# A routed expert layer whose block outputs are scattered plainly into four places per row, in place of accumulated into two sums

### Which function is being tuned?

```python
w_group = ...  # top 2 of 4 groups, masked and normalised
w_exp = ...    # top 2 of 4 experts in each group, likewise
tw = (w_group[:, :, None] * w_exp * SCALE).reshape(N, E)
out = jnp.zeros_like(xf)
for e in range(E):
    h = jax.nn.silu(xf @ W1[e]) * (xf @ W3[e])
    out = out + tw[:, e:e + 1] * (h @ W2[e])
...
h = h + out
```

### Which lines change?

Every row of the result gets K = 4 places in a DRAM table `yk` (2 KB per row), one for each choice, and one block's scatter writes each of its rows to the place of that choice, without an addition. No two scatters write the same place, so the wait for the scatter before last goes. `yk` is cleared by eight DMAs near the start (each row of 2 KB, where `acc1` had 512 B). The lists now carry two numbers for each slot, the row and the choice: the one-hot codes are multiplied by both, on GpSimd for the first list (`spread_first`) and on VectorE for the second (`over_rows`, three passes in place of one, now behind block 1 and not block 0), the list matmuls have twice the columns, and three small passes in `save_list` make the scatter's index `to`. The residual is kept in `h2tab` and loaded during the blocks. At the end the four places of each row are loaded (four DMAs of 2 KB pieces in place of eight of 512 B pieces), and three passes for each quarter add them and the residual, in place of one. `slot_over` has a buffer of its own.

```diff
-    k[:, KD_TOK:KD_TOK + NT] = RT * np.arange(NT)[None, :] + p[:, None] + 1
+    b, m, t = np.unravel_index(np.arange(B * K * TB), (B, K, TB))
+    k[:, KD_TOK:KD_TOK + B * K * TB] = RT * (b * TB + t)[None, :] + p[:, None] + 1
+    k[:, KD_K:KD_K + B * K * TB] = m
+    k[:, KD_LANE:KD_LANE + NB] = np.arange(NB) % K
...
-            sp.dma_start(x2tab[C:ROWS, :], blank[:, 0:XW]).then_inc(s["tab_in"], 16)
-            sp.dma_start(acc[0][C:ROWS, :], blank[:, 0:D]).then_inc(s["acc_in"], 16)
-            sp.dma_start(acc[1].rearrange("r n -> (r n)").rearrange("(p a c) -> p a c", p=128, c=XW + 4),
-                         blank[:, :].unsqueeze(1).to_broadcast([128, ROWS // (XW + 4), XW + 4])).then_inc(s["acc_in"], 16)
+            sp.dma_start(x2tab[1 + C:ROWS, :], blank[:, 0:XW]).then_inc(s["tab_in"], 16)
+            sp.dma_start(x2tab[0:1, :], blank[0:1, 0:XW]).then_inc(s["tab_in"], 16)
+            sp.dma_start(h2tab[C:C + 64, :], blank[0:64, 0:D]).then_inc(s["h2_in"], 16)
+            of = yk_dram.rearrange("(t k) n -> t (k n)", k=K)
+            for i in range(8):
+                sp.dma_start(of[1 + i * 140:1 + (i + 1) * 140, :], blank[0:70, :].unsqueeze(1).to_broadcast([70, 2, K * D]))\
+                    .then_inc(s["yk_clear"], 16)
             sp.dma_start(ids_wide[:, :], d["ids"].rearrange("b l -> (b l)").partition_broadcast(WROWS)).then_inc(s["idswide_in"], 16)
...
 
-            def load_sums(q, a, buf, arrived):
+            def windows(table, width, b, first, n):
+                return bass.AP(table.tensor, table.offset + (b * CB + first * FPW * V) * width, [[width, WROWS], [FPW * V * width, n], [1, width]])
+
+            sp.wait_ge(s["list2_done"], 1)
+            for b in range(B):
+                sp.dma_start(yr[:, b * NWIN:(b + 1) * NWIN, :], windows(h2tab, D, b, 0, NWIN)).then_inc(s["yr_in"], 16)
+
+            for i in range(4):
+                sp.wait_ge(y_out[i], 16 * (NB // 4))
+            for q in range(4):
                 b, w = divmod(q, 2)
-                rows = bass.AP(acc[a].tensor, (b * CB + w * TPW * FPW * V) * D, [[D, WROWS], [FPW * V * D, TPW], [1, D]])
-                sp.dma_start(buf[:, q * TPW:(q + 1) * TPW, :], rows).then_inc(arrived[q], 16)
-
-            for a in range(2):
-                sp.wait_ge(y_out[a], 16 * (NB // 2))
-            for q in range(4):
-                load_sums(q, 0, ya, ya_in)
-                load_sums(q, 1, yb, yb_in)
+                sp.dma_start(yk[:, q * TPW:(q + 1) * TPW, :, :].rearrange("p w k n -> p w (k n)"),
+                             windows(of[1:ROWS, :], K * D, b, w * TPW, TPW)).then_inc(yk_in[q], 16)
...
+            def spread_first(b):
+
+                n = K * TB
+                at = slice(b * n, (b + 1) * n)
+                code = slot_first[:, at, E:2 * E]
+                pool.wait_ge(s["code_ready"], b + 1)
+                pool.tensor_tensor(slot_first[:, at, 0:E], code,
+                                   kd[0:RT, KD_TOK + b * n:KD_TOK + (b + 1) * n].unsqueeze(2).to_broadcast([RT, n, E]), ALU.mult)\
+                    .then_inc(s["tok_ready"], 1)
+                pool.wait_ge(s["tok_ready"], b + 1)
+                pool.tensor_tensor(code, code,
+                                   kd[0:RT, KD_K + b * n:KD_K + (b + 1) * n].unsqueeze(2).to_broadcast([RT, n, E]), ALU.mult)\
+                    .then_inc(s["first_ready"], 1)
+
+            spread_first(0)
+            spread_first(1)
+
...
                 pool.wait_ge(s["yg_ready"], b + 1)
-                if b >= 2:
-                    pool.wait_ge(y_out[b % 2], 16 * (b // 2))
-                pool.indirect_dma_start(acc[b % 2], bass.IndirectOffsetOnAxis(idx[:, b:b + 1], 0), yg[:, b % 4, :], None,
-                                        compute_op=ALU.add).then_inc(y_out[b % 2], 16)
+                pool.indirect_dma_start(yk_dram, bass.IndirectOffsetOnAxis(to[:, b:b + 1], 0), yg[:, b % 4, :], None)\
+                    .then_inc(y_out[b % 4], 16)
 
             pool.wait_ge(s["idx_ready"], 1)
-            pool.wait_ge(s["tab_in"], 16 * 5)
+            pool.wait_ge(s["tab_in"], 16 * 6)
             for b in range(NG8):
                 gather(b)
-            pool.wait_ge(s["acc_in"], 16 * 4)
+            pool.wait_ge(s["yk_clear"], 16 * 8)
+            pool.wait_ge(s["to_ready"], 1)
             for b in range(NB):
+                if b == E:
+                    pool.wait_ge(s["to_ready"], 2)
                 scatter(b)
...
-                    last = mm(ps[:, 7, 0:E], slot_rows[:, i, :], slot_first[:, i, :], start=i == 0, stop=i == NT * K - 1)
+                    last = mm(ps[:, 7, 0:2 * E], slot_rows[:, i, :], slot_first[:, i, :], start=i == 0, stop=i == NT * K - 1)
...
-                    last = mm(ps[:, 7, 64:64 + NO], slot_rows[:, i, :], slot_over[:, i, :], start=i == 0, stop=i == NT * K - 1)
+                    last = mm(ps[:, 7, 64:64 + 2 * NO], slot_rows[:, i, :], slot_over[:, i, :], start=i == 0, stop=i == NT * K - 1)
...
-                dve.tensor_tensor(slot_first[:, b * n:(b + 1) * n, :], batch_of[:, b, :].unsqueeze(2).to_broadcast([RT, n, E]),
+                dve.tensor_tensor(slot_first[:, b * n:(b + 1) * n, E:2 * E], batch_of[:, b, :].unsqueeze(2).to_broadcast([RT, n, E]),
                                   kd[0:RT, KD_FIRST:KD_FIRST + E].unsqueeze(1).to_broadcast([RT, n, E]),
-                                  ALU.is_equal).then_inc(s["first_ready"], 1)
+                                  ALU.is_equal).then_inc(s["code_ready"], 1)
                 dve.wait_ge(s["masks_set"], 4)
                 for i in range(n):
-                    t = b * TB + i % TB
-                    dve.tensor_scalar(slot_rows[:, b * n + i, :], slot_at[:, :], slot_of[:, b, i:i + 1], kd[0:RT, KD_TOK + t:KD_TOK + t + 1],
-                                      ALU.is_equal, ALU.mult).then_inc(s["rows_ready"], 1)
+                    dve.tensor_scalar(slot_rows[:, b * n + i, :], slot_at[:, :], slot_of[:, b, i:i + 1], None, ALU.is_equal)\
+                       .then_inc(s["rows_ready"], 1)
 
             def save_list(at, n, arrived, ready, empty, first):
 
+                of = slice(first, first + n)
                 dve.wait_ge(s[arrived], 1)
-                link(dve.tensor_scalar(empty[:, :], ps[:, 7, at:at + n], 0.0, kd[:, KD_TRASH:KD_TRASH + 1], ALU.is_equal, ALU.mult))
-                dve.scalar_tensor_tensor(out=idx[:, first:first + n], in0=ps[:, 7, at:at + n], scalar=-1.0, in1=empty[:, :],
-                                         op0=ALU.add, op1=ALU.add).then_inc(s[ready], 1)
+                link(dve.tensor_scalar(empty[:, :], ps[:, 7, at:at + n], 0.0, None, ALU.is_equal))
+                dve.scalar_tensor_tensor(out=idx[:, of], in0=empty[:, :], scalar=kd[:, KD_TRASH:KD_TRASH + 1],
+                                         in1=ps[:, 7, at:at + n], op0=ALU.mult, op1=ALU.add).then_inc(s[ready], 1)
+                link(dve.tensor_tensor(lane[:, of], empty[:, :], kd[:, KD_LANE + first:KD_LANE + first + n], ALU.mult))
+                link(dve.tensor_tensor(lane[:, of], lane[:, of], ps[:, 7, at + n:at + 2 * n], ALU.add))
+                dve.wait_ge(s[ready], 1)
+                dve.scalar_tensor_tensor(out=to[:, of], in0=idx[:, of], scalar=float(K), in1=lane[:, of],
+                                         op0=ALU.mult, op1=ALU.add).then_inc(s["to_ready"], 1)
...
-                dve.tensor_tensor(slot_over[:, :, :], batch_of[:, :, :].rearrange("p b i -> p (b i)").unsqueeze(2).to_broadcast([RT, n, NO]),
-                                  code[0:RT, :].unsqueeze(1).to_broadcast([RT, n, NO]), ALU.is_equal).then_inc(s["over_ready"], 1)
+                match = slot_over[:, :, NO:2 * NO]
+                link(dve.tensor_tensor(match, batch_of[:, :, :].rearrange("p b i -> p (b i)").unsqueeze(2).to_broadcast([RT, n, NO]),
+                                       code[0:RT, :].unsqueeze(1).to_broadcast([RT, n, NO]), ALU.is_equal))
+                link(dve.tensor_tensor(slot_over[:, :, 0:NO], match,
+                                       kd[0:RT, KD_TOK:KD_TOK + n].unsqueeze(2).to_broadcast([RT, n, NO]), ALU.mult))
+                dve.tensor_tensor(match, match, kd[0:RT, KD_K:KD_K + n].unsqueeze(2).to_broadcast([RT, n, NO]), ALU.mult)\
+                   .then_inc(s["over_ready"], 1)
...
-                    dve.wait_ge(y_out[b % 2], 16 * ((b - 4) // 2 + 1))
+                    dve.wait_ge(y_out[b % 4], 16 * (b // 4))
...
+                if b == 1:
+                    over_rows()
                 if b == 0:
-                    over_rows()
-                if b == 1:
                     over_experts()
...
-                dve.wait_ge(ya_in[q], 16)
-                dve.wait_ge(yb_in[q], 16)
-                dve.tensor_tensor(ya[:, q * TPW:(q + 1) * TPW, :], ya[:, q * TPW:(q + 1) * TPW, :], yb[:, q * TPW:(q + 1) * TPW, :],
-                                  ALU.add).then_inc(s["ys_ready"], 1)
+                ws = slice(q * TPW, (q + 1) * TPW)
```

(66 more changed lines are left out.)

### What does the profiler show before the change?

One profiled execution on the slowest core, in us unless ns is written; L12 is line 12 of the kernel. 1 busy time (PEld: TensorE's weight loads), 2 busy tenths in 40 slices (PEclk: granted clock), 3 DMA queues, 4 the chain that ended last, 5 costly groups with the idle time before them and its releaser, 6 DMA issues.

```text
span 295.1 us, 5744 instructions
## 1 busy us (share of the span) xinstructions
PE 232.4 (79%) x1900; PEld 216.2 (73%) x1900; DVE 178.7 (61%) x574; ACT 128.8 (44%) x250; POOL 164.3 (56%) x178
## 2 busy tenths in 40 slices
PE   3648988999843156599999999998989898983085
PEld 1548857999743123599999999998979898972084
DVE  3559499999899999363333366664656455433032
ACT  3634585787722000132233376665656564640011
POOL 1291510376750001758878878787787787867300
PEclk9999999999975555599999999999999999997558
DMA  7727600841117999203323323323332332323368
GB/s 235 208 47 172 181 0 0 347 189 41 39 37 223 422 271 412 73 25 50 49 38 50 48 40 45 45 46 41 45 51 39 49 49 40 47 30 35 70 186 233
DMA packets 27108, 31.37 MB, mean 106 GB/s; under 512 B 6559, under 2 KB 23111, under 8 KB 26728
## 3 DMA queue, kind: packets, MB, share of 16 engines
q1 hardware_dynamic: 18384, 23.25, 24.8%
q0 software_dynamic: 8448, 6.69, 16.5%
q10 hardware_dynamic: 248, 1.07, 1.0%
HBM read 23.87 MB, written 7.14 MB: 105 GB/s over the span
## 4 chain that ended last, share of the span: by engine, by line
PE 33%; issue 21%; DVE 21%; POOL 10%; DMA 10%; ACT 2%; SPq 1%; DVEq 0%; ACTq 0%; POOLq 0%
POOL xg L533 8%; PE ps L972 6%; PE ps L978 6%; DMA acc_dram<-yg,idx 6%; PE ps L993 5%; PE ps L1024 3%; DVE region_a L1136 3%; DMA projb<-in_proj_b_dram 3%; POOL acc_dram L541 2%; PE ps L873 2%; PE ps L778 2%; DVE region_a L1290 2%; PE ps L931 2%; DVE region_a L1152 1%; PE ps L759 1%
## 5 line engine op out<-in xcount | busy, mean ns | idle before, releaser
L541 POOL DMA_INDIRECT acc_dram<-yg,idx x48 | 77.0, 1605 | 19.8 <-issue 12.9
L533 POOL DMA_INDIRECT xg<-x2tab_dram,idx x48 | 47.9, 997 | 42.9 <-DVE idx L1297 28.5
L1385 DVE TENSOR_TENSOR hT<-sil,ps 128x512 f32<-128x512 f32 x48 | 32.8, 684 | 31.9 <-PE ps L978 22.5
L681 ACT ACTIVATE xTb<-ps 128x128 f32<-128x128 f32 x48 | 13.3, 277 | 73.5 <-PE ps L958 72.8
L695 ACT ACTIVATE w_up<-wall 128x1024 f32 x32 | 33.8, 1057 | 12.9 <-issue 12.9
L993 PE MATMUL ps<-w_down,hT 128*128 128x128 f32 x256 | 34.1, 276 | 2.0 <-DVE w_down L1411 1.7
L972 PE MATMUL ps<-xTb,w_up 128*128 128x128 f32 x256 | 34.0, 276 | 0.0
L978 PE MATMUL ps<-xTb,w_up 128*128 128x128 f32 x256 | 33.8, 275 | 0.0
L688 ACT ACTIVATE sil<-ps 128x512 f32<-128x512 f32 x48 | 28.1, 584 | 11.9 <-PE ps L972 11.9
L993 PEld LDWEIGHTS ps<-w_down,hT 128*128 128x128 f32 x256 | 31.1, 192 | 2.6 <-DVE w_down L1411 2.1
L978 PEld LDWEIGHTS ps<-xTb,w_up 128*128 128x128 f32 x256 | 31.2, 192 | 0.0
(11 more groups left out here) (204 smaller groups left out, 456.0 us busy)
## 6 DMA issues: line engine op xcount, KB each, us to landing
wall<-in_wexp_dram SPq DMA_DIRECT2D x16, 768.0 KB, 8.5
out_dram<-region_b SPq DMA_DIRECT2D x8, 256.0 KB, 2.4
ids_wide<-in_ids_dram SPq DMA_DIRECT2D x1, 1792.0 KB, 11.9
region_a<-acc_dram SPq DMA_DIRECT2D x8, 168.0 KB, 3.8
wv<-in_wv_dram ACTq DMA_DIRECT2D x1, 1024.0 KB, 7.2
region_b<-in_pick_dram SPq DMA_DIRECT2D x1, 896.0 KB, 8.2
xg<-x2tab_dram,idx POOLq DMA_INDIRECT x48, 2.6
acc_dram<-yg,idx POOLq DMA_INDIRECT x48
```

Source lines behind the costliest of these rows:

```text
L533: pool.indirect_dma_start(xg[:, b % NG8, :], None, x2tab, bass.IndirectOffsetOnAxis(idx[:, b:b + 1], 0))\
L541: pool.indirect_dma_start(acc[b % 2], bass.IndirectOffsetOnAxis(idx[:, b:b + 1], 0), yg[:, b % 4, :], None, compute_op=ALU.add).then_inc(y ...
L1385: dve.tensor_tensor(hT[:, b % 2, :], sil[:, b % 2, :], ps[:, 2 + b % 2, :], ALU.mult).then_inc(s["gate_done"], 1)
```

### How fast was the old version?

| | |
|---|---|
| time, median of 3 runs | 295.89 us (295.7 to 296.3) |
| the profiled execution: its time, its span | 297.38 us, 295.1 us |
| busy: TensorE, VectorE, ScalarE, GpSimd | 232.4, 178.7, 128.8, 164.3 us |
| first gather issued | 116.75 us from the start |
| matmuls of the last block begin; last scatter issued | 267.49 us; 274.26 us |
| final one-hot matmuls | 281.67 to 291.5 us |
| the pass that writes `slot_over` (88x1536, VectorE), once | 1.74 us |
| the 24 passes that write `slot_rows` of the second half (VectorE) | 110.26 to 115.8 us |

### What happened to the run time?

Faster: a run takes 2.4% less time than it did.

The changed kernel takes 288.12 us (287.56 to 288.72, 4 runs), against 295.79 us (294.94 to 296.3, 4 runs): a ratio of 0.9757, 95% interval 0.9719 to 0.9795, 7.7 us less. Its profiled execution took 288.5 us, with a span of 286.7; that of the kernel before took 297.38 us, 1.6 above its median, so the two spans lie 8.4 us apart and not 7.7.

The account below looks back on a forecast made before the run. The prediction took GpSimd's queue to bound the blocks behind block 16, and TensorE to bound them all after the change. 12.7 us gained minus 4.8 added gave 7.9 us less, 288 us, with a range of 283 to 298.

Parts of the forecast that it names:

- The scatter's price: GpSimd's queue: the adding scatter's extra 0.6 us over a gather is the addition's cost, so a plain scatter takes 1.0 us.
- TensorE bounds all blocks: Blocks: GpSimd's queue period falls from 3.17 to about 2.6 us, under TensorE's 2.79, so TensorE sets the pace.
- 12.7 us less: Blocks to results in DRAM: 31 remaining blocks at 2.79 us end at 265 us, against 277.7 before.
- 1.3 us lost where three list passes hold VectorE in block 1: Block 1: three passes of 1.74 us hold VectorE while TensorE waits for a gate, about 1.3 us more.
- only behind block 16: Old kernel's blocks: GpSimd's queue at 3.17 us per block bounds them behind block 16; TensorE still passed at 2.79 there.
- The queue stops for landings: Old kernel's scatters: each waits for the one before last, the last landing in 3.40 us; the change removes this wait.
- least favourable case: Blocks: plain scatter stays 1.6 us, landing waits give back about 5, additions take 7: 298 us; slower had chance 0.17.
- About 1 us more in the front for GpSimd's two code passes: Before the first gather: GpSimd's two code passes add about 1 us.
- 2.5 us more at the end: End of the kernel: loading twice the bytes and three sums in place of one add about 2.5 us.
- the three sums: End: three sums, the first twice as wide, may take about 2.1 us, where one sum took 0.57.
- The first load: End: the first load, twice the bytes in longer pieces, may take 3.7 us, where it took 2.77.
- the prediction counted 4.8: Whole kernel: added costs of about 1 us in front, 1.3 in block 1 and 2.5 at the end, 4.8 together.

### Why was the prediction right, and where two of its terms were not?

**Main cause.** The kernel is faster because a plain indirect scatter occupies GpSimd for 1004 ns where the adding one took 1605. GpSimd's queue does one scatter and one gather for each block. Before, it needed 3.17 us for the pair, more than TensorE's 2.79 us for the block's matmuls. Now it would need about 2.6 (1.00 and 0.98, with 0.30 us before each), so TensorE sets the pace. With only the addition put into the changed kernel its scatter took 1602 ns, the pace was 3.18 us, and the kernel took 300.9 us and not 288.1. With only the addition taken out of the kernel before, it took 280.9 us and not 295.9.

- **The scatter's price: right.** The prediction took the 0.6 us by which an adding scatter exceeds a gather for the cost of the addition, and forecast 1.0 us. It said that no row proved this; the two runs just told do.
- **TensorE bounds all blocks: right.** Blocks follow each other at 2.79 us to the end. The forecast was 12.7 us less, with 1.3 us lost where three list passes hold VectorE in block 1, 11.4 together. From the first gather to the last landing 160.9 us became 149.0, 11.9 less (147.9 to 148.7 in four more kernels with the same scatters); in block 1 TensorE waited 1.7 us for the gate. The prediction let GpSimd's queue bound the blocks only behind block 16, at 174 us. In fact the queue gave out a scatter every 3.17 us from the third one on, and TensorE was held up only behind 204 us, when the buffers between them were used up. The sum does not change by this.
- **The queue stops for landings: only at its very end.** The prediction took landing waits for a second cost of the old queue, and about 5 us of gain in its least favourable case. With the wait put back into the changed kernel it took 287.4 us, no longer than without. With adding scatters the wait does cost: GpSimd stood before the adding scatters for 0.3 us as a rule, but the last eight, which have no gathers between them, spread over 15.75 us with the wait and 13.01 without it. That is 2.7 us, 2.27 of it before a single scatter, read from one execution of each kernel. The last adding scatter took 3.4 us to land, a plain one 2.24.
- **About 1 us more in the front for GpSimd's two code passes: wrong.** The first gather came no later. GpSimd's two code passes took 0.83 us each and ended at 109.8 us in the second half, while VectorE still wrote the rows that the lists need, until 113.1; the list matmuls caught up and ended 0.3 us behind it. VectorE's 24 list passes of each half, which no longer multiply, took 5.20 us in place of 5.44, 0.48 us less for both. The profiled execution was even 2.6 us ahead, of which this is about 0.5 and 2.1 are a stretch of sixteen matmuls near 26 us that takes 3.7 us in some executions and 2.0 in others, with or without the change.
- **2.5 us more at the end: too little, it was 6.1.** (By the other executions of either end, 17.4 and 18.3 us against 22.8 to 23.5, it is 4.5 to 6.1.) Of the terms, the three sums were right (2.14 us against 2.1). The first load took 4.92 us (4.6 to 5.0 in four other kernels) and not 3.7, so the one-hot matmuls began 7.3 us behind the last landing where they had begun 4.0 behind it. And one term was missing, 3.2 us behind the matmuls: VectorE's copies of the output stand behind twelve sums in its program, the stores wait for them in order, the DMA engines idle from 275 to 279 us and then have 1.8 MB to store. With half the loads left out the end was 1.6 to 2.3 us shorter, with one copy moved ahead of the last sums 1.0 to 1.7. The rest of the 6.1 was not taken apart.

The mechanism was foreseen, but that the total of 288 us was met so closely is luck, because two misses cancel: 3.6 us too much in the front (1 forecast, -2.6 in that execution) and 3.6 too little at the end (2.5 against 6.1). Of the first, 2.1 us belong to the stretch of sixteen matmuls and so to the two executions that happened to be profiled, not to the change.

What the change pays for its plain scatters can be read from the run with the addition put back, which has all of the change's costs and no plain scatters: 300.9 us, about 5 above the kernel before, though the wait is gone in it. The kernel before with plain scatters alone, which computes something else, shows what the gain is without them: 14.9 us. By its 280.9 us the four places cost 7.2 us in the changed kernel, where the prediction counted 4.8.

The Trainium skill, "DMA: Bandwidth & Descriptors", section "Rules for kernel authors", says that an accumulating DMA reads its destination and writes it later with nothing to hold the bytes between, so that the earlier DMA's semaphore must be waited for. That is what the wait between scatters into one table was for, and what four separate places do without. No run here shows a lost addition.

### What carries over to other kernels?

Where a queue alternates gathers and scatters, compare the sum of one of each with the period of the engine it feeds, not its busy share: GpSimd was busy 56% of the span and still set the pace. Buffers between the two can hide this for long (here until 204 us), so read the pace of the queue itself, in early blocks too. An addition inside a scatter cost the issuing engine 0.6 us here for the same bytes, and separate places summed once at the end were the cheaper trade; the waits that go with the addition were worth 2.7 us with it and nothing without it. Then look at what the new work at the end stands in front of in its engine's program: sums ahead of output copies stopped the stores though the data was there.

### What was not expected of the hardware?

The page's line on the software DMA queue, for the kernel before (queue, kind: packets, MB, share of 16 engines):

```profile
q0 software_dynamic: 8448, 6.69, 16.5%
```

and for the changed kernel:

```profile
q0 software_dynamic: 3072, 6.69, 8.0%
```

The same 48 gathers and 48 scatters move the same 6.69 MB, but with additions there are 8448 packets and with plain scatters 3072, and their share of the DMA engines' time halves. If the gathers keep their packets and the plain scatters have as many, which is an estimate, an adding scatter has 144 packets and a plain one 32. The kernel with the addition put back has 8448 again. The Trainium skill, "DMA: Bandwidth & Descriptors", section "SWDGE vs HWDGE vs iDMA", says that for DMAs issued by GpSimd its own cores compute the descriptors in software. GpSimd's time per scatter and the packet count do move together here.

In block 1 of the changed kernel GpSimd's DMA instructions were slower while VectorE's list passes ran, as the timeline shows:

```profile
130.31 1.74 DVE L1360 TENSOR_TENSOR slot_over<-batch_of,code 88x1536 f16<-88x1536 f32 x1
...
131.02 1.91 POOL L569 DMA_INDIRECT yk_dram<-yg,to  x1 [0.30 <-issue]
...
132.09 1.75 DVE L1362 TENSOR_TENSOR slot_over<-slot_over,kd 88x1536 f16<-88x1536 f16 x1
...
133.23 1.45 POOL L563 DMA_INDIRECT xg<-x2tab_dram,idx  x1 [0.30 <-issue]
```

A scatter took 1.91 us and a gather 1.45, against means of 1.00 and 0.98. The extra time is about what was left of the VectorE pass then running: the scatter began 1.03 us before that pass ended (at 132.05) and took 0.91 longer, the gather began 0.61 before the end of the next (at 133.84) and took 0.47 longer. In the kernel with the addition put back a gather began 1.7 us before such a pass ended and took 2.56 us. The Trainium skill, "SBUF — State Buffer", section "SBUF: two separate sides", says that VectorE and GpSimd share one pair of ports and that one of them can shut the other out for a whole instruction, a VectorE instruction with two inputs in SBUF (as these passes have) only one of GpSimd's that reads SBUF. These rows agree with that; no run here takes the passes away.

Sixteen identical 128x128 matmuls near 26 us took 2.02 us in four of the eight profiled executions and 3.67 to 3.76 in the other four, at a granted clock of 1.00 in both. What slows them is open.
